# Three 128x512 products of the identity with w1, ahead of the feed-forward in each layer of the first half's encoder

### Which function is being tuned?

```python
def _encoder_layer(x, Wq, bq, Wk, bk, Wv, bv, Wo, bo, W1, b1, W2, b2, ln1_s, ln1_b, ln2_s, ln2_b):
    h = _layernorm(x, ln1_s, ln1_b)
    q, k, v = ...                                    # h @ W + b, 16 heads of 8
    attn = _linear_attention(q, k, v).reshape(b, t, d)
    x = x + (attn @ Wo + bo)
    h = _layernorm(x, ln2_s, ln2_b)
    h = jax.nn.relu(h @ W1 + b1) @ W2 + b2           # 128 -> 512 -> 128
    return x + h
```

### Which lines change?

The wait for `w1` moves from behind the first transposes to right behind the output projection. Three products follow it, each with the identity as one operand and all 512 columns of `w1` as the other, into bank 6, the even bank of unit 3. Nobody reads them: the next to write that bank is `turn_up(1)`. They raise no semaphore. Being in the loop, they run in each of the four layers.

```diff
                             mm = pe.matmul(bank(2 * u + 1)[:, b * P:(b + 1) * P], atT[u // 2][:, cols(u)][:, b * P:(b + 1) * P], wo[:, :], start=True, stop=True)
                         mm.then_inc(wo_mm, 1)
 
+                    pe.wait_ge(w1_in, i * 32 + 32)
+                    for _ in range(3):
+                        pe.matmul(bank(2 * (UNITS - 1)), ident[:, :], w1[:, :], start=True, stop=True)
+
                     def turn_up(s):
...
                     turn_up(0)
-                    pe.wait_ge(w1_in, i * 32 + 32)
                     up(0)
                     turn_up(1)
                     pe.wait_ge(w2_in, i * 32 + 32)
```

### What does the profiler show before the change?

How to read it: one execution, slowest core, us unless ns; L and a number is a source line. 1 busy time by engine, 2 the same in 40 slices (tenths; PEclk the granted TensorE clock), 3 DMA queues, 4 the chain that set the end, 5 groups by cost and what they waited for, 6 DMA issues and landing times.

```text
span 1396.3 us, 17900 instructions
## 1 busy us (share of the span) xinstructions
PE 1046.0 (75%) x5079; PEld 690.8 (49%) x5082; DVE 961.9 (69%) x3098; ACT 679.3 (49%) x1774; POOL 474.8 (34%) x461
## 2 busy tenths in 40 slices
PE   5888846655767278877575689778998865888999
PEld 4766713334445145554443344433444444666887
DVE  7555587987577887778878868545668678665332
ACT  4444437433666245665237634265667634633321
POOL 4333347410654144445237500333334403311100
PEclk9999957766878678887577789999998986989999
DMA  4100110000000000000010001011110120222343
GB/s 138 29 23 30 29 32 1 1 0 1 10 22 10 5 18 14 18 9 1 1 54 1 1 22 61 23 46 50 54 46 23 50 76 23 70 90 77 122 147 116
DMA packets 41762, 53.88 MB, mean 39 GB/s; under 512 B 6448, under 2 KB 20672, under 8 KB 41664
## 3 DMA queue, kind: packets, MB, share of 16 engines
q1 hardware_dynamic: 41488, 52.24, 12.0%
q0 software_dynamic: 176, 0.53, 0.1%
HBM read 51.71 MB, written 1.05 MB: 38 GB/s over the span
## 4 chain that ended last, share of the span: by engine, by line
PE 48%; DVE 28%; ACT 9%; issue 7%; POOL 6%; DVEq 1%; DMA 0%; POOLq 0%; SPq 0%; ACTq 0%
PE psum L1739 7%; PE psum L1750 6%; PE psum L1725 6%; PE psum L1816 2%; PE psum L1508 2%; PE psum L1484 2%; PE psum L1603 2%; PE psum L1327 2%; PE psum L1823 2%; PE psum L1466 2%; ACT far L1034 2%; PE psum L1404 2%; PE psum L1557 2%; POOL Wk L711 2%; DVE nmax L2131 1%
## 5 line engine op out<-in xcount | busy, mean ns | idle before, releaser
L2259 DVE TENSOR_TENSOR big<-psum,qe 128x512 f32<-128x512 f32 x106 | 72.9, 688 | 159.8 <-PE psum L1750 76.9
L1187 ACT ACTIVATE qe<-psum 128x512 f32<-128x512 f32 x106 | 62.3, 595 | 127.3 <-PE psum L1739 127.1
L1725 PE MATMUL psum<-big,wexp 128*128 128x256 f32 (+1 forms) x340 | 117.4, 461 | 0.0
L1034 ACT ACTIVATE far<-far,half_far,fmul 128x128 bf16<-128x128 bf16 x256 | 103.0, 488 | 22.9 <-DVE hit L2034 22.9
L2047 DVE MAX8 near<-Wk 128x8 f32<-128x128 f32 x512 | 103.0, 276 | 0.0
L668 POOL TENSOR_SCALAR veps<-mv 128x4 f32<-128x4 f32 x35 | 8.8, 252 | 267.0 <-DVE mv L1953 267.0
L766 POOL TENSOR_TENSOR Wk<-Wk,far 128x1024 f32<-128x1024 f32 x32 | 68.2, 2135 | 70.3 <-ACT far L1034 70.3
L1725 PEld LDWEIGHTS psum<-big,wexp 128*128 128x128 f32 x340 | 70.5, 207 | 31.0 <-issue 22.3
L1750 PE MATMUL psum<-xin,wexp 128*128 128x512 f32 x128 | 70.0, 630 | 13.7 <-DVE far L2259 8.3
L1404 PE MATMUL psum<-ident,Wk 128*128 128x128 f32 x256 | 48.6, 360 | 42.1 <-POOL Wk L711 39.3
L1739 PE MATMUL psum<-xin,wexp 128*128 128x512 f32 x128 | 77.7, 693 | 2.4 <-DVE vaug L2699 1.5
(11 more groups left out here) (359 smaller groups left out, 2867.5 us busy)
## 6 DMA issues: line engine op xcount, KB each, us to landing
wexp<-in_mg SPq DMA_DIRECT2D x48, 256.0 KB, 2.6
wexp<-in_mu SPq DMA_DIRECT2D x48, 256.0 KB, 3.0
wexp<-in_md SPq DMA_DIRECT2D x48, 256.0 KB, 3.1
w<-in_aw SPq DMA_DIRECT2D x8, 256.0 KB, 2.8
w<-in_w2a SPq DMA_DIRECT2D x8, 256.0 KB, 2.6
wqkv<-in_aw SPq DMA_DIRECT2D x8, 192.0 KB, 2.2
ctxt<-in_ctx SPq DMA_DIRECT2D x5, 256.0 KB, 4.2
xin<-in_x SPq DMA_DIRECT2D x4, 256.0 KB, 2.9
```

What stands on the lines that cost most here:

```text
L1034: ins = act.activation(far[t][:, hd, :], far[t][:, hd, :], ACT.Identity, bias=half_far[:, 0:1], scale=fmul[t][:, hd:hd + 1])
L1187: act.activation(sg_of[k >= EARLY][k % 2], bank(5 + k % 2), ACT.Silu).then_inc(silu_done, 1)
L1725: mm = pe.matmul(bank(4)[:, 0:w], wd[l % 2][:, c + j, :], hid_of[k >= EARLY][k % CH][:, j * w:(j + 1) * w], start=first and j == 0, stop=l ...
L2259: dve.tensor_tensor(hid_of[k >= EARLY][k % CH], bank(U_BANK[k]), sg_of[k >= EARLY][k % 2], ALU.mult).then_inc(hu_done, 1)
```

### How fast was the old version?

| | |
|---|---|
| timed runs | 1394.71, 1395.84, 1397.26 us; median 1395.84 |
| the profiled execution | 1398.07 us, its span 1396.3 us |
| granted TensorE clock over the span | 0.828 |
| busy: TensorE, VectorE, ScalarE, GpSimd | 1046.0 (75%), 961.9 (69%), 679.3 (49%), 474.8 us (34%) |
| pause of TensorE ahead of turn_up(0), each layer | 3.24 us |

### What was predicted before the run?

The prediction took TensorE, slowed by half clock after its wait for the norm, to bound the encoder. Gains of 8.27 and 0.51 us, costs 0: 1395.84 - 8.78 = 1387.1 us, own range 1385 to 1390 (0.80), 8 in 10 from 1384 to 1391.5.

### Did it help?

Run time stayed within half a per cent, down by 0.35%.

The changed kernel takes 1391.08 us (median of 9 runs, 1385.35 to 1393.04) against 1395.84 before (9 runs, 1393.38 to 1398.05). The ratio is 0.9965, with a 95% interval of 0.9951 to 0.998: 4.8 us faster, between 2.8 and 6.8. Timed again later beside the kernel before it was 1389.99 against 1396.82 us, ratio 0.9955 (0.9943 to 0.9966): 6.8 us between the medians, 4.7 to 8.0 by the interval. The profiled execution of the changed kernel took 1390.57 us with a span of 1388.8, 7.5 us less than the 1396.3 of before.

The account below looks back on a forecast made before the run.

Parts of the forecast that it names:

- What bounds the place: First half's encoder: TensorE waits 3.24 us for the norm's h, then its own speed, partly at half clock, sets the end.
- The cost of the three products: Between output projection and transposes of h: 2.71 us per layer inside the 3.24 us pause, ending 0.5 us early.
- the cover: GpSimd's and VectorE's norm work during the pause hides the products; a norm over 0.5 us faster would expose the excess.
- The norm beside them and the moved wait: In the pause: the products don't delay the norm's h, and the earlier wait for w1 costs nothing; both 0.
- What the clock gives back: Four encoder layers: up(0), the first slot's up products, gains 8.27 us, the transposes ahead of it 0.51; sum 8.78 us.
- The 1.18 taken as a floor: Time from the transposes' start to the first up product, 1.18 us, could hardly shrink since h comes in two parts.
- The rule of the Trainium skill: Between fill and up(0), 1.7 us of only transposes: the clock could fall all the same and the gain be nothing.
- The first rival: Clock falls behind the fill anyway: no change, 1395.8 us (0.07, shared with the third rival), or half the layers held, 1391.4 (0.09).
- what follows the encoder starts earlier by the sum: Behind the encoder: the whole 8.78 us gain carries through, as no transfer in the chain could hold it back.
- the third rival: Later stages lose the gain as other clock falls shift: some 1.3 us either way, hardly 6; shares 0.07 and 0.04.
- the outer range: Whole kernel's time: the range for 8 in 10, from 1384 to 1391.5 us, reaching to the clock held in half the layers.
- The second rival: In the pause the fill runs at half clock, 6.24 us, ending after h: 1399.0 us; slower from 5.4 us fill; 0.04 shared.

Follow-up runs that it names:

- The kernel with six: The changed kernel with six products of the identity with w1 per layer in place of three: 1396.35 us, ratio 1.0000 against the kernel before.

### Why the prediction came out as it did

- **What bounds the place**: as said. TensorE's own speed set the end of each layer from up(0) on; the layers lost what up(0) lost. One reading is to be put right: that the clock falls shortly after the pause, when the slowed products have begun, fits layers 0 and 2 only. In layers 1 and 3 it fell some 0.3 us before the transposes began, inside the pause; these are the two layers that lost a microsecond more. In the window ahead of layer 1's transposes (74.01) TensorE is idle and the clock already averages 0.72:

```profile
73.50:74.00 0.50, 0.00 (x0) 0.00 (x0) 0.50 (x3) 0.00 (x0) 0.00 (x0) 0.72 0.00 0
```

- **The cost of the three products**: 2.71 us were taken, 2.74 measured. They end at 31.89 + 2.74 = 34.63 and leave 0.66 us of idle time, where 0.5 was forecast. The kernel with six shows that the cover was needed.
- **The norm beside them and the moved wait**: 0, as forecast. h lets TensorE start 5.19 us after L1802 does (35.29 - 30.10), 5.20 before; the kernel with the wait alone shows no gain.
- **What the clock gives back**: 8.78 us forecast, 8.51 measured at the encoder's end. The two terms were split a little otherwise. up(0) gave 22.75 - 4 x 3.80 = 7.55 us instead of 8.27, since it takes 3.80 us and not up(1)'s 3.62. The stretch from the transposes to the first up product shrank to 1.09 us in all layers, which gave 0.86 instead of 0.51. The 1.18 taken as a floor was none: the kernel with the wait alone has 1.09 too, with up(0) longer by at least as much, so some 0.1 us a layer of this split is the moved wait's and not the clock's.
- **The rule of the Trainium skill** ("TensorE: Matmul & The Clock Gate", section "Part 4: PE-mode transpose"), that transposes don't count as other products do: it would have let the clock fall behind the fill. With three products it stayed at 1.00 over 1.75 us of idle time and transposes (34.63 to 36.38) in every layer, so the rule did not decide here; whether transposes count for less was not tested by itself. The first rival's clock held in half the layers came about in no layer of the changed kernel; the kernel with two products comes nearest to it, with one layer of four lost.
- **The step that failed** is the last one, "what follows the encoder starts earlier by the sum", and with it the price set on the third rival, "some 1.3 us either way, and hardly by 6". The median came down by 4.8 us (6.8 in the second timing), so 3.7 (1.7) us of the encoder's 8.5 did not arrive. It is the prediction's own sign of being wrong, "if the encoder ends 8 to 9 us earlier and the whole does not". What the runs show in its place is a spread of the later stages: the changed kernel's own two profiled executions differ by 2.0 us at an encoder end alike to 0.1, and the four pairs of undelayed profiled executions of the two kernels differ by 7.5 to 10.0 us in their spans where the encoders differ by 8.05 to 8.51. The spread of three timed runs was too small a sample for this price: eleven runs of the kernel before in one series lay between 1391.21 and 1400.07 us.
- **The number was held by luck.** The forecast's own range, 1385 to 1390, was missed; the outer range held 1391.08 because it had been drawn to reach to a loss of half the gain. The time lies 0.3 us from the 1391.4 of the clock held in half the layers, which did not happen: from the time alone a reader would have picked the wrong cause.
- **The second rival**'s point of no gain, 5.4 us of fill, was near: six products at full clock took 5.32 us and gave a ratio of 1.0000. But by that sum next to nothing should have been left at the encoder's end too, and 1.9 us were; that the time shows none of them looks like the same shortfall as above.

What stays open: why the timed medians give back more of the encoder's gain than the profiled spans do. The profiled executions of the kernel before took 1398.07 and 1398.72 us, above their timed medians (1395.84 and 1396.96); those of the changed kernel, 1390.57 and 1388.61, lie a little below theirs (1391.08 and 1389.99). The later stages' clock can make a difference of this size, as the changed kernel's two profiles show; that it does so in the timed runs, which have no profile, was not shown, and the cause of the missing 1.7 to 3.7 us stays open.

### What carries over to other kernels?

Where an engine's pause is followed by work that is itself the bound, look at the granted clock of the work behind the pause, not only at the pause: here four pauses of 3.2 us, which cost nothing themselves, made 8.5 us behind them. In this kernel a fill had to leave little of the pause (0.66 us held in all layers; in one execution each, 1.5 lost one in four and 2.4 lost all) and to end before the real work came, since its excess was paid nearly in full; and in a row of pauses all had to be closed, as a fill in some of them gave 2 us where closing all gave 7. Of a gain early in a long program, count only what a second timing confirms, because the later stages of one and the same kernel moved by 2 us between executions. And when a probe such as an added delay changes something far away, look there for what else it changed before the shift is called the cause: here a wait of VectorE was 0.33 us longer.

### What did the runs show of the hardware that was not expected?

- The falls in the encoder come at the same places of the work in two executions of one kernel: up(0) had 5.19, 6.21, 5.16, 6.19 us in one profiled execution of the kernel before and 5.20, 6.21, 5.16, 6.19 in the other, which ran 0.37 us earlier there. With a start moved by three operations of VectorE they are 5.88, 4.99, 6.11, 5.11, with six 5.15, 6.19, 5.15, 6.18.
- The clock fell while TensorE was idle as well as behind a pause: 0.72 on average from 73.5 to 74.0 us of the kernel before, ahead of the transposes of h in layer 1 (74.01).
- A third of a microsecond went with the state of the clock in a stretch of 40 us: with a pause of 0.83 to 0.85 us ahead of the transposes near 700 us the clock held in ten executions, with 1.15 to 1.18 it fell in four; 32 records behind it took some 3.7 or 6.84 us, the stretch 6.6 us longer.
